# Adjacency product and layer norm: two product units and both DVE low parts in a step's first turn, Pool's root moved ahead

## The chip, the core and the metric

One NeuronCore of a Trainium2 chip runs the whole kernel. The metric is the device time of one execution in microseconds (us); lower is better.

## What is computed

```python
def adjacent_mat(adj):
    adj = adj + jnp.eye(adj.shape[0], dtype=adj.dtype)
    deg = jnp.sum(adj, axis=1)
    dinv = jnp.where(deg > 0, deg ** (-0.5), 0.0).astype(adj.dtype)
    return dinv[:, None] * adj * dinv[None, :]
adj = adjacent_mat((A_c + A_c.T) * 0.5)
y = Coefficient2 @ adj        # Coefficient2 = A_c = adj, 2048 x 2048
y = y @ x                     # x is 2048 x 512
out = layernorm(x + y)
```

All in float32. The kernel computes `x + A (D (S (D x)))`, where S = A + A^T + 2I (its factor 1/2 goes into the scales) and D is the diagonal of `dinv`. A row of x can be scaled only when the degree of its row is known, so degrees, scaling and the first product run together.

## The kernel before

The 2048 rows are NB = 16 blocks of 128; a matrix is a grid of 128 x 128 tiles. Each float32 operand is split into a high part (`_hi`, written by ACT with rounding to fp32r) and a low part (`_lo`, the difference, made by DVE), and each product tile is three matmuls of 128 x 512 (`passes`, L425 to L428). Three such matmuls on one tile are called a unit here (`multiply_unit`, L485).

**Steps.** The first phase, "the steps", goes over k = 0 to 15. Step k adds the block row k of A and the transposed block column k, from the diagonal to the right, in chunks of up to four tiles (`chunks_of`). For chunk i PE transposes the tiles of the column into one PSUM bank (`transpose_cols`, L456; one bank from step 2 on, so that the transposes of chunk i + 1 wait until DVE has read chunk i), and DVE adds them to the row in place and keeps the row sum (`add_chunk`, L718). Chunks are called c0, c1, c2 below. The last chunk of each row, its four last tiles, is the "lot", which has buffers of its own. Steps 2 and 3 have four chunks, steps 4 to 7 three, 8 to 11 two, step 12 one.

**Mirrors.** For steps 2 to 12, PE also transposes the summed row k - 1, chunk by chunk, into a second PSUM bank (`mirror`, L465), and ACT stores each (`store_mirrors`, L594). They are called m0 (the lot), m1, m2 and so on. All share one bank, so m2 waits for ACT's store of m1. Step 8 has three mirrors, the last with one tile.

**Degree and scaling.** At a step's end DVE makes the degree (`degrees`) from the row sum and from a column sum that PE makes out of `col_acc` (`col_sums`, L480, a matmul of one column, below "cs"). Pool makes `dinv` as a power (`invert_root`, L390). In the next step ACT stores m0 and then writes u_hi = x * dinv (`u_high`, L624), DVE writes the lot's low part (`lot_low`, L763) and u_lo (`u_low`, L775). Pool adds the row to the running column sums: `main_part`, the wide one, after u_low; and one tile of the next row (`accumulate(k + 1, k + 2, k + 3, s_near)`, "near sum"). It also adds 2I to a diagonal tile.

**Order of work.** Every engine runs its own program in the order written, and semaphores join them. PE's order in a step is set by the loop at L536: a turn does one chunk of columns, one mirror, and one unit of the product if one is ready by then (units of step k - 2, or others after all columns and mirrors). `col_sums(k)` stands at the end of the first turn. After the steps PE runs the rest of the product and then the second product, each with one matmul behind the other.

Of the kernel before, what the change touches and what calls it, by code (L numbers as in the profile page):

```python
def build(nc, x, adj, out):
# [6 lines left out]
    ALU = mybir.AluOpType  # L8
# [5 lines left out]
    NB = N // P  # L14
    G = 4
    NR = NB - G
# [28 lines left out]
    with ctx:  # L45
# [212 lines left out]
        def near_chunk(k):  # L258

            return chunk_at(k) + next(i for i, (b0, b1) in enumerate(chunks_of(k)) if b0 <= k + 1 < b1) + 1  # L260
# [5 lines left out]
        def main_part(k):  # L266
            return (k + 2, NR) if k + 2 < NR else None
# [106 lines left out]
        @block.gpsimd  # L374
        def _(pool):
            nc.gpsimd.memset(ident[:], 0.0).then_inc(s_const, 1)
            nc.gpsimd.memset(ones[:], 1.0).then_inc(s_const, 1)
            nc.gpsimd.memset(ident2[:], 0.0).then_inc(s_const, 1)
            nc.gpsimd.memset(mhalf[:], -0.5).then_inc(s_const, 1)
            pool.wait_ge(s_const, 4)  # L380
            for t, v in ((ident, 1.0), (ident2, 2.0)):
                nc.gpsimd.affine_select(out=t[:], in_=t[:], compare_op=ALU.not_equal, fill=v, base=0,
                                        pattern=[[-1, P]], channel_multiplier=1).then_inc(s_ident, 1)
            pool.wait_ge(s_ident, 2)

            def accumulate(k, b0, b1, signal):
                nc.gpsimd.tensor_tensor(col_acc[:, b0 - 1:b1 - 1], col_acc[:, b0 - 1:b1 - 1], row(k, b0, b1),
                                        ALU.add).then_inc(signal, 1)

            def invert_root(k):  # L390
                pool.wait_ge(s_safe, k + 1)
                nc.gpsimd.tensor_tensor(deg_pow[:, k:k + 1], deg_safe[:, k:k + 1], mhalf[:],
                                        ALU.pow).then_inc(s_pow, 1)
                pool.wait_ge(s_pow, k + 1)
                pool.wait_ge(s_pos, k + 1)
                nc.gpsimd.tensor_tensor(dinv[:, k:k + 1], deg_pow[:, k:k + 1], deg_pos[:, k:k + 1],
                                        ALU.mult).then_inc(s_dinv, 1)

            for k in range(NB):
                invert_root(k)  # L400
                if k >= 1 and main_part(k):
                    pool.wait_ge(s_ul, k + 1)
                    pool.wait_ge(s_wlo, k + 1)
                    accumulate(k, *main_part(k), s_cb)
                if k + 1 < NB - 1:
                    pool.wait_ge(s_add, near_chunk(k + 1))
                    pool.wait_ge(s_ca, last_parts(k + 1))
                    pool.wait_ge(s_cb, main_parts(k + 1))
                    pool.wait_ge(s_near, k + 1)
                    accumulate(k + 1, k + 2, k + 3, s_near)  # L410
                if 1 <= k < NR:
                    diag = store[:, k, k - 1]
                    nc.gpsimd.tensor_tensor(diag, diag, ident2[:], ALU.add).then_inc(s_diag, 1)

            def rstd_of(q, j):
                pool.wait_ge(s_veps, q + 1)
                nc.gpsimd.tensor_tensor(rstd[:, j:j + 1], var_eps[:, j:j + 1], mhalf[:], ALU.pow).then_inc(s_rstd, 1)  # L417

            with pool.Fori(0, NB // 2) as i:
                for j in range(2):  # L420
                    rstd_of(2 * i + j, j)

        @block.tensor
        def _(pe):
# [94 lines left out]
            for k in range(1, NB):  # L519
# [7 lines left out]
                if k > NR:  # L527
# [4 lines left out]
                    multiply_rest(0, [t])  # L532
                    mirror_corner(k - 1)
                    multiply_rest(0, range(t + 1, t + CB))
                first = k <= NR
                while cols_left or mirrors_left or units_left:  # L536
                    if cols_left:
                        i, (b0, b1) = cols_left.pop(0)
                        if k < HALVED and i == 2:
                            pe.wait_ge(s_tail[k - 1], 16)  # L540
                            pe.wait_ge(s_in[k], 32)
                        transpose_cols(k, i, b0, b1)
                    if mirrors_left:
                        n, (i, b0, b1) = mirrors_left.pop(0)
                        mirror(k - 1, n, i, b0, b1)
                    if units_left and (units_left[0][0] < k - 1 or k == 1 or not cols_left and not mirrors_left):
                        multiply_unit(*units_left.pop(0))
                    if first:
                        col_sums(k)
                        first = False  # L550
            multiply_rest(0, range(CB * (NB - NR - 1), NB - 1))
            for unit in units[done_by(NB - 1):]:
                multiply_unit(*unit)
# [157 lines left out]
        def _(dve):  # L711
# [82 lines left out]
            for k in range(NB):  # L794
                n = len(chunks_of(k))
                for i, (b0, b1) in enumerate(chunks_of(k)):
                    add_chunk(k, i, b0, b1)
                    if k == 1 and i == 0:
                        first_low(0)
                    if 2 <= k < NR and i == 0:  # L800
                        lot_low(k - 1)
                    if 2 <= k < NR and i == 1:
                        u_low(k - 1)
                degrees(k)
                if k == 0:
# [124 lines left out]
```

## Time and profile before

| what | value |
|---|---|
| time, median of 3 runs | 405.88 us (405.76 to 406.12) |
| profiled execution, its own time | 405.41 us |
| its span, first to last instruction | 403.6 us |
| mean granted TensorE clock | 0.998 |
| busy: PE / PE weight loads / DVE / ACT / POOL | 97% / 81% / 60% / 29% / 13% |

The time lies 1.8 us above the span. PE is busy nearly all the time, but its ends are modelled and consecutive matmuls overlap in the records, so a short idle of PE shows best as the distance of two starts. All rows below come from the profiled execution.

### The profile page before, as it was taken

The numbers are of one execution on the slowest core, as the hardware profiler recorded it, in microseconds if no ns is written. First come the engines' busy times: TensorE is split into PE (matmuls) and PEld (weight loads), VectorE is DVE, ScalarE is ACT, GpSimd is POOL, SyncE is SP. The second block draws the span as 40 slices with busy tenths as digits, with TensorE's granted clock in tenths as the row PEclk, the third lists the DMA queues.
The fourth block names the chain that finished last, engine by engine and source line by source line (L and its number), as shares of the span: only waits on it lengthen the run. The fifth ranks groups of instructions, "written<-read, shape, count | busy, mean of one in ns | idle before, by whom it ended". The sixth has DMA issues, their size and how long they took to land.

```text
span 403.6 us, 5561 instructions
## 1 busy us (share of the span) xinstructions
PE 392.1 (97%) x1881; PEld 325.8 (81%) x1881; DVE 241.8 (60%) x472; ACT 116.3 (29%) x202; POOL 52.6 (13%) x92
## 2 busy tenths in 40 slices
PE   7988999999999999999999999999999999999994
PEld 7877887878888888888888888888888888888883
DVE  1777879864532622222663367777778778877742
ACT  1555445532332422211222211211222222221200
POOL 1155755631000000000000000000000000000000
PEclk9999999999999999999999999999999999999999
DMA  7999765440037761262322455555655666645300
GB/s 233 341 339 345 191 206 172 137 122 4 0 71 164 166 139 38 49 158 52 105 54 53 109 136 147 138 147 132 154 142 144 156 156 155 151 130 147 92 26 26
DMA packets 68481, 54.76 MB, mean 136 GB/s; under 512 B 3696, under 2 KB 56816, under 8 KB 68464
## 3 DMA queue, kind: packets, MB, share of 16 engines
q1 hardware_dynamic: 68464, 54.54, 51.5%
q8 instruction: 10, 0.16, 0.2%
q14 instruction: 7, 0.06, 0.0%
HBM read 41.94 MB, written 4.19 MB: 114 GB/s over the span
## 4 chain that ended last, share of the span: by engine, by line
issue 73%; PE 18%; SPq 3%; DMA 2%; DVE 2%; POOL 1%; POOLq 0%; ACT 0%; DVEq 0%
PE ps L426 4%; PE ps L428 4%; PE ps L427 4%; PE ps L462 3%; PE ps L470 2%; DMA lots_s<-adj 2%; POOL rstd L417 1%; SPq L319 1%; SPq L325 1%; SPq L304 0%; DVE store L718 0%; SPq L301 0%; PE ps L483 0%; DVE col_acc L742 0%; DVE lots_s L718 0%
## 5 line engine op out<-in xcount | busy, mean ns | idle before, releaser
L699 ACT ACTIVATE w_hi<-store 128x512 fp32r<-128x512 f32 x64 | 39.8, 632 | 122.9 <-DVE store L848 122.9
L426 PE MATMUL ps<-u_hi,w_hi 128*128 128x512 f32 x176 | 69.6, 395 | 0.0
L428 PE MATMUL ps<-u_hi,store_lo 128*128 128x512 f32 x176 | 68.5, 389 | 0.0
L427 PE MATMUL ps<-u_lo,w_hi 128*128 128x512 f32 x176 | 68.5, 389 | 0.0
L848 DVE STREAM_TRANSPOSE store<-store 128x512 f32<-128x512 f32 x64 | 65.6, 1072 | 0.0
L790 DVE SCALAR_TENSOR_TENSOR z_raw<-ps,dinv_half,z_raw 128x512 fp32r<-128x512 f32 x16 | 11.9, 750 | 73.2 <-ACT z_raw L645 73.2
L426 PE MATMUL ps<-z,w_hi 128*128 128x512 f32 x128 | 49.8, 389 | 0.0
L427 PE MATMUL ps<-z,w_hi 128*128 128x512 f32 x128 | 49.8, 389 | 0.0
L428 PE MATMUL ps<-z,store_lo 128*128 128x512 f32 x128 | 49.8, 389 | 0.0
L426 PE MATMUL ps<-store_lo,w_hi 128*128 128x512 f32 x128 | 49.8, 389 | 0.0
L427 PE MATMUL ps<-store_lo,w_hi 128*128 128x512 f32 x128 | 49.8, 389 | 0.0
L428 PE MATMUL ps<-store_lo 128*128 128x512 f32 x128 | 49.8, 389 | 0.0
L417 POOL TENSOR_TENSOR rstd<-var_eps,mhalf 128x1 f32<-128x1 f32 x16 | 8.8, 547 | 287.4 <-DVE var_eps L898 287.4
L854 DVE TENSOR_TENSOR store_lo<-store,w_hi 128x512 fp32r<-128x512 f32 x64 | 43.2, 682 | 2.5 <-ACT w_hi L699 2.5
L428 PEld LDWEIGHTS ps<-u_hi,store_lo 128*128 128x128 f32 x176 | 33.0, 188 | 7.0
L426 PEld LDWEIGHTS ps<-u_hi,w_hi 128*128 128x128 f32 x176 | 33.1, 188 | 6.5
L427 PEld LDWEIGHTS ps<-u_lo,w_hi 128*128 128x128 f32 x176 | 33.1, 188 | 6.3
L645 ACT ACTIVATE z_raw<-ps,dinv_half 128x512 fp32r<-128x512 f32 x16 | 10.9, 689 | 85.5 <-PE ps L428 75.0
L891 DVE TENSOR_TENSOR y_out<-ps,x_res 128x512 f32<-128x512 f32 x16 | 11.1, 692 | 35.0 <-PE ps L428 35.0
L428 PEld LDWEIGHTS ps<-z,store_lo 128*128 128x128 f32 x128 | 24.0, 188 | 5.1
L427 PEld LDWEIGHTS ps<-store_lo,w_hi 128*128 128x128 f32 x128 | 24.1, 188 | 5.0
L426 PEld LDWEIGHTS ps<-store_lo,w_hi 128*128 128x128 f32 x128 | 24.0, 188 | 5.0
(88 smaller groups left out, 560.0 us busy)
## 6 DMA issues: line engine op xcount, KB each, us to landing
store<-adj SPq DMA_DIRECT2D x71, 256.0 KB, 4.5
u_x<-x SPq DMA_DIRECT2D x16, 256.0 KB, 5.1
z<-z_raw SPq DMA_DIRECT2D x32, 128.0 KB, 2.3
store_lo<-z_raw SPq DMA_DIRECT2D x32, 128.0 KB, 2.3
x_res<-x SPq DMA_DIRECT2D x16, 256.0 KB, 2.6
out<-y_out SPq DMA_DIRECT2D x16, 256.0 KB, 2.0
lots_s<-adj SPq DMA_DIRECT2D x13, 256.0 KB, 4.4
col_slot<-adj SPq DMA_DIRECT2D x6, 448.0 KB, 7.1
```

What stands on the lines that cost most here:

```text
L417: nc.gpsimd.tensor_tensor(rstd[:, j:j + 1], var_eps[:, j:j + 1], mhalf[:], ALU.pow).then_inc(s_rstd, 1)
L426: nc.tensor.matmul(out_, hi, mov_hi, start=first, stop=False)
L427: nc.tensor.matmul(out_, hi, mov_lo, start=False, stop=False)
L428: return nc.tensor.matmul(out_, lo, mov_hi, start=False, stop=last)
L462: last = nc.tensor.transpose(tp[bank_of(k, i)][:, b - b0], src[:, 0], ident[:])
L470: last = nc.tensor.transpose(tp[1][:, b - b0], row(k, b, b + 1)[:, 0], ident[:])
L645: nc.scalar.activation(z_raw[:, n % 2, 0], src, ACT.Copy, scale=dinv_half[:, m:m + 1]).then_inc(s_zh, 1)
L699: nc.scalar.activation(w_hi2(j)[:, CB * g:CB * g + CB], turned[j][:, CB * g:CB * g + CB], ACT.Copy).then_inc(s_hi2, 1)
L790: nc.vector.scalar_tensor_tensor(z_raw[:, n % 2, 1], src, dinv_half[:, m:m + 1], z_raw[:, n % 2, 0], ALU.mult, ALU.subtract).then_inc(s_zl, 1)
L848: nc.vector.transpose(turned[j][:, CB * g:CB * g + CB].rearrange("p t (q u) -> p u t q", u=NS), strips[j][:, :, g].rearrange("p u (t b) -> ...
L854: nc.vector.tensor_tensor(w2_lo[j][:, tiles], turned[j][:, tiles], w_hi2(j)[:, tiles], ALU.subtract).then_inc(s_lo2, 1)
L891: nc.vector.tensor_tensor(y_out[:, j], acc2[j], x_res[:, j], ALU.add).then_inc(s_res, 1)
```

## The change

Four things move; no instruction is added or removed.

PE: in steps 2 to 11, a step's first turn may take two units, its second turn none, later turns one as before. By the rule of which unit is ready, steps 2 and 3 have no second unit for their first turn, so that a unit moves in steps 4 to 11. `col_sums(k)` moves from the first turn to the end of the second in steps 2 to 12.

DVE: in steps 2 to 11, `u_low(k - 1)` moves from behind the add of c1 to behind `lot_low(k - 1)`, ahead of the add of c1.

Pool: in steps 1 to 11 the near sum of row k, the one that `col_sums(k + 1)` needs, stands behind the root of step k and not ahead of it, with the diagonal behind it and the wide sum last. For steps 12 to 14 it keeps its place ahead of the root.

```diff
--- before.py
+++ after.py
@@ -396,21 +396,25 @@
                 nc.gpsimd.tensor_tensor(dinv[:, k:k + 1], deg_pow[:, k:k + 1], deg_pos[:, k:k + 1],
                                         ALU.mult).then_inc(s_dinv, 1)
 
+            def sum_next(k):
+                pool.wait_ge(s_add, near_chunk(k))
+                pool.wait_ge(s_ca, last_parts(k))
+                pool.wait_ge(s_cb, main_parts(k))
+                pool.wait_ge(s_near, k)
+                accumulate(k, k + 1, k + 2, s_near)
+
             for k in range(NB):
+                if NR <= k < NB - 1:
+                    sum_next(k)
                 invert_root(k)
+                if 1 <= k < NR:
+                    sum_next(k)
+                    diag = store[:, k, k - 1]
+                    nc.gpsimd.tensor_tensor(diag, diag, ident2[:], ALU.add).then_inc(s_diag, 1)
                 if k >= 1 and main_part(k):
                     pool.wait_ge(s_ul, k + 1)
                     pool.wait_ge(s_wlo, k + 1)
                     accumulate(k, *main_part(k), s_cb)
-                if k + 1 < NB - 1:
-                    pool.wait_ge(s_add, near_chunk(k + 1))
-                    pool.wait_ge(s_ca, last_parts(k + 1))
-                    pool.wait_ge(s_cb, main_parts(k + 1))
-                    pool.wait_ge(s_near, k + 1)
-                    accumulate(k + 1, k + 2, k + 3, s_near)
-                if 1 <= k < NR:
-                    diag = store[:, k, k - 1]
-                    nc.gpsimd.tensor_tensor(diag, diag, ident2[:], ALU.add).then_inc(s_diag, 1)
 
             def rstd_of(q, j):
                 pool.wait_ge(s_veps, q + 1)
@@ -532,7 +536,7 @@
                     multiply_rest(0, [t])
                     mirror_corner(k - 1)
                     multiply_rest(0, range(t + 1, t + CB))
-                first = k <= NR
+                turn = 0
                 while cols_left or mirrors_left or units_left:
                     if cols_left:
                         i, (b0, b1) = cols_left.pop(0)
@@ -543,11 +547,12 @@
                     if mirrors_left:
                         n, (i, b0, b1) = mirrors_left.pop(0)
                         mirror(k - 1, n, i, b0, b1)
-                    if units_left and (units_left[0][0] < k - 1 or k == 1 or not cols_left and not mirrors_left):
-                        multiply_unit(*units_left.pop(0))
-                    if first:
+                    for _ in range(1 if k == 1 or k >= NR or turn > 1 else 2 - 2 * turn):
+                        if units_left and (units_left[0][0] < k - 1 or k == 1 or not cols_left and not mirrors_left):
+                            multiply_unit(*units_left.pop(0))
+                    if k <= NR and turn == (k > 1):
                         col_sums(k)
-                        first = False
+                    turn += 1
             multiply_rest(0, range(CB * (NB - NR - 1), NB - 1))
             for unit in units[done_by(NB - 1):]:
                 multiply_unit(*unit)
@@ -799,7 +804,6 @@
                         first_low(0)
                     if 2 <= k < NR and i == 0:
                         lot_low(k - 1)
-                    if 2 <= k < NR and i == 1:
                         u_low(k - 1)
                 degrees(k)
                 if k == 0:
```

PE's program in step 5, before, from the second tile of the first chunk. Rows of L462 are columns, L470 mirrors, L426 to L428 a unit, L483 the column sum.

```order
L462 MATMUL ps<-ident,col_slot_56 128x128 x3
L470 MATMUL ps<-ident,lots_s_61 128x128 x4
L426 MATMUL ps<-u_hi,lots_r_63 128x512
L427 MATMUL ps<-u_lo,lots_r_63 128x512
L428 MATMUL ps<-u_hi,lots_r_63 128x512
L483 MATMUL ps<-ones,col_acc 128x1
L462 MATMUL ps<-ident,col_slot_56 128x128 x3
L470 MATMUL ps<-ident,store 128x128 x3
L426 MATMUL ps<-u_hi,lots_r_63 128x512
L427 MATMUL ps<-u_lo,lots_r_63 128x512
L428 MATMUL ps<-u_hi,lots_r_63 128x512
L462 MATMUL ps<-ident,col_slot_56 128x128 x4
```

The same place in the changed kernel, where four lines more stand above the code (L466, L474, L430 to L432, L487).

```order
L466 MATMUL ps<-ident,col_slot_56 128x128 x3
L474 MATMUL ps<-ident,lots_s_61 128x128 x4
L430 MATMUL ps<-u_hi,lots_r_63 128x512
L431 MATMUL ps<-u_lo,lots_r_63 128x512
L432 MATMUL ps<-u_hi,lots_r_63 128x512
L430 MATMUL ps<-u_hi,lots_r_63 128x512
L431 MATMUL ps<-u_lo,lots_r_63 128x512
L432 MATMUL ps<-u_hi,lots_r_63 128x512
L466 MATMUL ps<-ident,col_slot_56 128x128 x3
L474 MATMUL ps<-ident,store 128x128 x3
L487 MATMUL ps<-ones,col_acc 128x1
L466 MATMUL ps<-ident,col_slot_56 128x128 x4
```

The second unit (the three rows behind the second mirror) has moved ahead of the second chunk, and the column sum behind the second mirror, so that between the end of the second chunk and the third there are one mirror and the column sum.

DVE's program in step 5, before: L718 adds a chunk, L763 is the lot's low part, L775 is u_lo.

```order
L718 SCALAR_TENSOR_TENSOR store,part_sum<-ps,store 128x512
L763 TENSOR_TENSOR lots_r_63<-lots_s_61,lots_r_63 128x512
L718 SCALAR_TENSOR_TENSOR store,part_sum<-ps,store 128x384
L775 SCALAR_TENSOR_TENSOR u_lo<-u_x,dinv,u_hi 128x512
L718 SCALAR_TENSOR_TENSOR lots_s_61,part_sum<-ps,lots_s_61 128x512
L725 TENSOR_REDUCE row_sum<-part_sum 128x1
```

The same place in the changed kernel.

```order
L723 SCALAR_TENSOR_TENSOR store,part_sum<-ps,store 128x512
L768 TENSOR_TENSOR lots_r_63<-lots_s_61,lots_r_63 128x512
L780 SCALAR_TENSOR_TENSOR u_lo<-u_x,dinv,u_hi 128x512
L723 SCALAR_TENSOR_TENSOR store,part_sum<-ps,store 128x384
L723 SCALAR_TENSOR_TENSOR lots_s_61,part_sum<-ps,lots_s_61 128x512
L730 TENSOR_REDUCE row_sum<-part_sum 128x1
```

The low part u_lo now stands ahead of the add of the second chunk.

Pool's program from the wide sum of step 2 to the one of step 3, before: L392 and L396 are the root, L387 the sums, L413 the diagonal.

```order
L387 TENSOR_TENSOR col_acc<-col_acc,store 128x1024
L387 TENSOR_TENSOR col_acc<-col_acc,store 128x128
L413 TENSOR_TENSOR store<-store,ident_72 128x128
L392 TENSOR_TENSOR deg_pow<-deg_safe,mhalf 128x1
L396 TENSOR_TENSOR dinv<-deg_pow,deg_pos 128x1
L387 TENSOR_TENSOR col_acc<-col_acc,store 128x896
```

The same piece of the changed kernel.

```order
L387 TENSOR_TENSOR col_acc<-col_acc,store 128x1024
L392 TENSOR_TENSOR deg_pow<-deg_safe,mhalf 128x1
L396 TENSOR_TENSOR dinv<-deg_pow,deg_pos 128x1
L387 TENSOR_TENSOR col_acc<-col_acc,store 128x128
L413 TENSOR_TENSOR store<-store,ident_72 128x128
L387 TENSOR_TENSOR col_acc<-col_acc,store 128x896
```

The root's two rows now follow the wide sum at once; the near sum and the diagonal follow the root.

## Rows read from the trace of the kernel before

**Rows 1.** Windows view: us, PE, PEld, DVE, ACT, POOL busy, PEclk, DMA, GB/s.

```profile
200.00:300.00 100.00, 100.00 (x443) 82.80 (x442) 63.73 (x97) 23.50 (x39) 3.28 (x6) 1.00 0.50 121
```

**Rows 2.** Timeline, PE, steps 2, 3 and 9: start, length, what, [idle before].

```profile
23.79 0.41 PE L462 MATMUL ps<-ident,col_slot 128*128 128x128 f32 x2 [0.68 <-DMA lots_s<-adj]
...
31.75 0.30 PE L462 MATMUL ps<-ident,col_slot 128*128 128x128 f32 x1 [0.56 <-DVE store L718]
...
32.53 0.66 PE L462 MATMUL ps<-ident,col_slot 128*128 128x128 f32 x4
...
66.59 0.66 PE L462 MATMUL ps<-ident,col_slot 128*128 128x128 f32 x4 [0.64 <-DVE store L718]
```

**Rows 3.** Timeline, PE, ACT and DVE, step 5.

```profile
42.26 0.27 PE L462 MATMUL ps<-ident,store 128*128 128x128 f32 x1
...
43.33 0.60 ACT L597 ACTIVATE store<-ps 128x512 f32<-128x512 f32 x1 [1.52 <-PE ps L470]
...
43.52 0.69 DVE L763 TENSOR_TENSOR lots_r<-lots_s,lots_r 128x512 fp32r<-128x512 f32 x1
...
43.83 0.71 ACT L624 ACTIVATE u_hi<-u_x,dinv 128x512 fp32r<-128x512 f32 x1
...
43.96 0.52 PE L462 MATMUL ps<-ident,col_slot 128*128 128x128 f32 x3
...
44.52 0.56 DVE L718 SCALAR_TENSOR_TENSOR store<-ps,store 128x384 f32<-128x384 f32 x1 [0.32 <-PE ps L462]
...
45.01 0.75 DVE L775 SCALAR_TENSOR_TENSOR u_lo<-u_x,dinv,u_hi 128x512 fp32r<-128x512 f32 x1
...
45.35 0.60 PE L462 MATMUL ps<-ident,col_slot 128*128 128x128 f32 x4
```

**Rows 4.** Timeline, ACT in steps 2 and 3; ACT, DVE and PE in step 7.

```profile
22.23 0.72 ACT L624 ACTIVATE u_hi<-u_x,dinv 128x512 fp32r<-128x512 f32 x1
...
30.09 0.71 ACT L624 ACTIVATE u_hi<-u_x,dinv 128x512 fp32r<-128x512 f32 x1
...
55.21 0.60 ACT L597 ACTIVATE store<-ps 128x512 f32<-128x512 f32 x1 [1.93 <-PE ps L470]
...
56.23 0.72 ACT L624 ACTIVATE u_hi<-u_x,dinv 128x512 fp32r<-128x512 f32 x1 [0.42 <-POOL dinv L396]
...
56.99 0.75 DVE L775 SCALAR_TENSOR_TENSOR u_lo<-u_x,dinv,u_hi 128x512 fp32r<-128x512 f32 x1 [0.50 <-ACT u_hi L624]
...
57.00 0.60 PE L462 MATMUL ps<-ident,col_slot 128*128 128x128 f32 x4
```

**Rows 5.** Waits view: who waited for whom, total us, times, longest.

```profile
ACT u_hi L624 <- POOL dinv L396: 6.5, 8, 1.7
```

**Rows 6.** Timeline, PE, step 8: last chunk's mirror, and the one behind it.

```profile
61.99 0.49 PE L470 MATMUL ps<-ident,store 128*128 128x128 f32 x3
...
63.15 0.30 PE L470 MATMUL ps<-ident,store 128*128 128x128 f32 x1
```

**Rows 7.** Timeline, PE, POOL and DVE, end of step 8 and step 9.

```profile
63.63 1.01 POOL L387 TENSOR_TENSOR col_acc<-col_acc,store 128x384 f32<-128x384 f32 x1 [2.45 <-DVE u_lo L775]
...
63.99 0.27 PE L462 MATMUL ps<-ident,store 128*128 128x128 f32 x1
...
64.04 1.15 DVE L742 TENSOR_TENSOR col_acc<-col_acc,lots_s 128x512 f32<-128x512 f32 x1
...
65.98 0.55 DVE L718 SCALAR_TENSOR_TENSOR store<-ps,store 128x384 f32<-128x384 f32 x1
```

**Rows 8.** Timeline, DVE, end of step 1: the column sum over the lot.

```profile
20.78 0.68 DVE L742 TENSOR_TENSOR col_acc<-col_acc,lots_s 128x512 f32<-128x512 f32 x1
```

**Rows 9.** Timeline, PE and DVE, step 12.

```profile
81.47 0.28 PE L483 MATMUL ps<-ones,col_acc 128*128 128x1 f32 x2
...
81.92 0.22 DVE L733 TENSOR_SCALAR deg<-ps,row_sum 128x1 f32<-128x1 f32 x1
...
84.59 0.50 PE L426 MATMUL ps<-u_hi,lots_r 128*128 128x512 f32 x1
```

## The prediction

> **What bounds the kernel now.** I read the windows first, to see where PE has air at all. From 200 to 300 us PE is busy 100.00 of 100 us, with 443 matmuls, 0.226 us each [rows 1]. The rest of the product and the second product are bound by PE alone, and the change moves nothing in them. So what PE loses or gains in the steps is lost or gained in the end. A unit is three such matmuls; in the steps I take 0.69 for it.
>
> Next, PE's timeline in the steps, for its waits. They are few. Step 2 waits 0.68 for a load ahead of c2, step 3 0.56 for DVE ahead of c2, step 9 0.64 for DVE ahead of c1 [rows 2]. Steps 4 to 7 show none ahead of c2, and step 5 stands for them. The last tile group ahead of c2 runs into it without an idle in the record, at 45.35 [rows 3]. That is the place the change touches.
>
> Then who stands behind whom there. c2's transposes go into the bank that DVE's add of c1 must have emptied. In step 5 c1 starts on PE at 43.96, DVE adds it from 44.52 to 45.08 and turns to u_lo from 45.01; PE, after c1's mirror and a unit, comes to c2 at 45.35, 0.27 after the add's end [rows 3]. The unit is what covers the add, and DVE's u_lo runs beside c2.
>
> **The change, part by part.**
>
> *u_lo ahead of c1's add.* u_lo needs u_high, and ACT does that only after it has stored m0: store at 43.33, u_high at 43.83, 0.50 later [rows 3]. Nothing in the change moves m0 or ACT's order. So u_lo can't start before about 0.76 after u_high's start (56.23 to 56.99, [rows 4]), takes 0.75, the next DVE instruction starts 0.07 before its end (45.08 against 45.01, [rows 3]), the add takes A, and PE starts 0.06 after the add's end (65.98 + 0.55 = 66.53, PE at 66.59, [rows 2, 7]). From the start of u_high to c2 that makes 0.76 + 0.75 - 0.07 + A + 0.06 = 1.50 + A. A is 0.69 for a chunk of four tiles (step 2 to 4), 0.56 for three (step 5), and by these two about 0.42 for two and 0.28 for one. The work that PE has ahead of c2 is the same in amount as before (two columns, two mirrors, two units, a column sum), so without the wait c2 would come when it came.
>
> - Step 2: u_high at 22.23 [rows 4], c2 possible at 24.42, before 23.79 [rows 2]: 0.63.
> - Step 3: 30.09 gives 32.28 against 31.75. Here c3 counts, since it was already behind u_lo and started at 32.53 [rows 2]. Now: c2 from 32.28, one tile, 0.30, its add 0.28, 0.06: 32.92, later by 0.39.
> - Step 5: 43.83 + 1.50 + 0.56 = 45.89 against 45.35: 0.54. Step 4 has the same pattern: taken at 0.54.
> - Step 7: Pool's root was late, so that ACT waited 0.42 [rows 4]. With the root early (below) u_high follows the store of 55.21 by 0.50: 55.71 + 1.50 + 0.28 = 57.49 against 57.00: 0.49. Step 6 likewise: 0.50.
>
> Together 0.63 + 0.39 + 0.54 + 0.54 + 0.50 + 0.49 = 3.09. Each can be smaller, down to 0.3, if c2 was held a little by something else already; and 0.65 if m0's store comes later. Below zero there is nothing, since c2 had no DVE wait in steps 4 to 7.
>
> *The unit that left turn two.* In steps 4 to 7 its going is in the sums above (where u_lo binds, not the missing cover). In step 8 there are two chunks, and what follows m1 is m2, which waits for ACT's store of m1. Before, m1 to m2 took 1.16 (61.99 to 63.15) with a unit of 0.69 between [rows 6]. Without it the store still takes its time: m1 to m2 stays about 1.1, with only the column sum (0.14) in it. PE did 0.69 of work there and does 0.14, having already waited some 0.1: 0.45 lost. Steps 9 to 11 have no third mirror; there the unit missing in turn two costs nothing, as three or more units of steps before follow at once.
>
> *The second unit in turn one.* In steps 2 to 8 it covers nothing that waited. In step 9 it does. Before, c0 to c1 took 63.99 to 66.59 = 2.60 [rows 2, 7]. In step 5 the same piece took 43.96 - 42.26 = 1.70 [rows 3], and step 9 has one tile (0.11) less, so 1.0 was waiting, for an add on DVE that came at the end of step 8's backlog (lot sum at 64.04, panel low part, add at 65.98 [rows 7]). Now c0 to c1 holds 1.59 + 0.69 - 0.14 = 2.14, with step 9 starting 0.45 later: c1 possible at 66.58 by PE. By DVE: step 8's add of c1 now stands behind u_lo, which puts the lot sum at about 64.18; if the piece from it to the add takes 1.94 as before, the add ends at 66.67 and PE starts at 66.73; if it is faster, PE binds. c1 comes when it came, and 0.55 less work lies behind it. Against the 0.45 of delay brought into the step, that is -0.95 (bounds -0.85 and -1.0).
>
> *Pool.* The root goes ahead of near sum and diagonal; ACT's waits for dinv, 6.5 us over 8 times [rows 5], shrink. They were no waits of PE. Their worth is that u_high can follow m0's store at all in steps 6, 7 and 9 to 11; it is in the sums above. The near sum now comes behind the root, yet PE asks for it one chunk later: hidden by the second unit and c1.
>
> The wide sum starts with u_lo's end, some 0.5 earlier in a step. In the trace the lot sum on DVE took 1.15 with a wide sum beside it (63.63 to 64.64, [rows 7]) and 0.68 in step 1, when Pool had not begun its wide sums [rows 8]. The wide sum now tends to be over before the lot sum; gains on DVE up to 0.5 per step lie beside PE's units and count only at step 9, where they are within the bounds given.
> The Trainium skill (GPSIMD Engine Reference, Key points) says that GpSimd shares its SBUF interfaces with VectorE and contends with DVE instructions that have two SBUF inputs; the two rows agree. By that rule u_lo and the lot's low part, both with two SBUF inputs, could be hit instead, if Pool were busy beside them; it would be up to another 0.5 a step.
> I don't take that, because Pool stands idle, waiting for u_lo, while DVE makes it (2.45 ahead of the wide sum [rows 7]).
>
> *The column sum at the second turn.* In steps 2 to 11 the degree needs it only after the last chunk. In step 12, with one chunk, it matters: cs ran at 81.47 and DVE took the degree at 81.92; the unit that needs u_lo(11), at the end of this chain, started at 84.59, where cs, 0.14, and the four units between (2.77) would have let it start at 84.38 [rows 9]. So the chain had no slack. cs comes a unit later (0.69); the old chain had some 0.15 between cs's end (81.75) and the degree, so +0.55; with less contention on DVE beside it I take 0.50 (0.2 to 0.6).
>
> **Sum.** 3.09 + 0.45 - 0.95 + 0.50 = 3.09 us. Against the profiled execution 405.41 + 3.1 = 408.5; the median before is 0.47 above it, so 409.0 in terms of the median.
>
> **The rivals.**
>
> - *Absorbed.* The six waits ahead of c2 come out at half, say because the add of c1 begins before u_lo's last part or m0's store comes sooner. 1.5 + 0.3 - 1.0 + 0.2 = +1.0 down to nothing if they are nearly gone: 405.9 to 406.7. For it: the handover times are from single rows. Against: each of them appears in two steps alike.
> - *Faster.* The point is u_lo's place: if u_high runs early enough that u_lo is finished when c1's transposes end, c2 waits for nothing and the gain of step 9 stands, with parts of steps 2 and 3. It decides if the waits of steps 2 to 8 stay below 0.15 each. At most the waits of [rows 2] come back, 0.68 + 0.56 + 0.64 = 1.9; about 404.6. Against it: u_high ended at 44.54 in step 5, at which time the changed PE is just starting c1 (43.96 + 0.69 - 0.14 = 44.51), and 1.4 of DVE work follow where 0.9 of PE's do.
> - *A second wait in each step.* Column sum and degree late in steps 8 to 11 as well, which puts DVE's backlog ahead of the next step's c1: 0.5 each in three or four steps, so 410.6 or so. For it: step 9 had just that backlog. Against: cs is ready 0.6 after c1's end, DVE's add of c1 takes 0.69.
> - *Contention on u_lo*, the rule above, 0.3 to 0.5 in six steps: 411.
>
> **How the numbers follow.** My forecast 0.76 (408.0 to 409.9 its own range); absorbed 0.09; faster 0.07; second wait or contention 0.08. A difference of over 0.2% is 0.8 us, about what can be told from no change. Slower takes the forecast, the heavier cases and a part of absorbed: 0.86. Same: 0.07. Faster: 0.07. The range for 8 in 10: down to 407.7, since three of the six waits may be at their lower bound, and up to 410.2 for the heavier cases.
>
> **What the profile of the changed kernel would show.** PE idle 0.3 to 0.6 ahead of c2 in steps 3 to 7, released by DVE's add (L723); in step 8 ahead of the one-tile mirror, released by ACT; nothing ahead of c1 in step 9; some 0.6 to 0.7 ahead of the unit of step 12. u_low right behind the lot's low part, itself waiting for ACT. ACT's waits for dinv gone in steps 3 to 8. I am wrong if PE shows no wait ahead of c2, if u_high starts before m0's store ends, or if new waits stand ahead of c0 or c1 in steps 9 to 11.

## The result, and the profile after

The changed kernel takes 409.38 us (median of 6 runs, 409.10 to 410.72) against 405.86 us before: ratio 1.0089, 95% interval 1.0078 to 1.0100, so slower by 3.5 us. It lies in the range 407.7 to 410.2, 0.4 above the predicted 409.0.

The page of the changed kernel, its span, the busy time of PE and DVE, and PE's granted clock in 40 slices:

```profile
span 408.9 us, 5561 instructions
PE 394.1 (96%) x1881; PEld 327.6 (80%) x1881; DVE 239.8 (59%) x472; ACT 116.6 (29%) x202; POOL 53.4 (13%) x92
...
PEclk9989999999999999999999999999999999999998
```

The profiled execution is the slowest of the six, with its own time 410.72. In one stretch of it the granted clock was below full. The window from 20 to 35 us of this kernel, columns as in [rows 1]:

```profile
20.00:35.00 15.00, 11.95 (x67) 9.66 (x65) 9.20 (x28) 6.59 (x12) 7.85 (x10) 0.89 1.10 344
```

0.89 is the mean of the stretch; the matmuls in it tell more. PE in step 2, start and length:

```profile
27.70 0.63 PE L432 MATMUL ps<-u_hi,lots_r 128*128 128x512 f32 x1
28.12 0.63 PE L430 MATMUL ps<-u_hi,lots_r 128*128 128x512 f32 x1
...
30.41 0.40 PE L430 MATMUL ps<-u_hi,lots_r 128*128 128x512 f32 x1
30.64 0.39 PE L431 MATMUL ps<-u_lo,lots_r 128*128 128x512 f32 x1
```

Starts are 0.42 to 0.43 apart here and 0.23 apart again from 30.41 on. The longer distance is the lower of the two clock levels, 1.2 GHz, and it lasts for some 3.5 us. PE had waited 1.28 ahead of c2 (24.77, below) and then worked without a pause; the seven or eight matmuls lost some 1.6 us (step 2 took 10.39 here and 8.80 in experiment 5). The other five timed executions had spans of 407.3 to 407.9 against 408.9 and a mean clock of 0.997 to 0.999, so this is no part of the change's 3.5 us. The kernels below that have the same wait in step 2 (1.27 in one, 1.28 in another) had no such stretch in their records. What set it off stays open.

Step 5, the answer to [rows 3]. PE's columns and column sum, ACT's store of m0 and u_high, DVE's low parts and add:

```profile
46.04 0.27 PE L466 MATMUL ps<-ident,store 128*128 128x128 f32 x1
...
47.11 0.60 ACT L602 ACTIVATE store<-ps 128x512 f32<-128x512 f32 x1 [1.52 <-PE ps L474]
...
47.29 0.69 DVE L768 TENSOR_TENSOR lots_r<-lots_s,lots_r 128x512 fp32r<-128x512 f32 x1
...
47.60 0.72 ACT L629 ACTIVATE u_hi<-u_x,dinv 128x512 fp32r<-128x512 f32 x1
...
48.35 0.75 DVE L780 SCALAR_TENSOR_TENSOR u_lo<-u_x,dinv,u_hi 128x512 fp32r<-128x512 f32 x1 [0.38 <-ACT u_hi L629]
...
48.95 0.28 PE L487 MATMUL ps<-ones,col_acc 128*128 128x1 f32 x2
...
49.02 0.55 DVE L723 SCALAR_TENSOR_TENSOR store<-ps,store 128x384 f32<-128x384 f32 x1
...
49.64 0.66 PE L466 MATMUL ps<-ident,col_slot 128*128 128x128 f32 x4 [0.40 <-DVE store L723]
```

u_high follows the store by 0.49, u_lo follows u_high by 0.75 and waits for it, the add of c1 follows u_lo, and PE, done with the column sum at 49.23, starts c2 at 49.64. Before, c2 came 3.09 after the step's start; now 3.60.

Step 2, with Pool beside DVE:

```profile
22.17 0.89 POOL L387 TENSOR_TENSOR col_acc<-col_acc,store 128x128 f32<-128x128 f32 x1
23.02 0.45 POOL L413 TENSOR_TENSOR store<-store,ident 128x128 f32<-128x128 f32 x1
...
23.05 0.97 DVE L780 SCALAR_TENSOR_TENSOR u_lo<-u_x,dinv,u_hi 128x512 fp32r<-128x512 f32 x1 [0.31 <-ACT u_hi L629]
23.94 0.68 DVE L723 SCALAR_TENSOR_TENSOR store<-ps,store 128x512 f32<-128x512 f32 x1
...
24.77 0.41 PE L466 MATMUL ps<-ident,col_slot 128*128 128x128 f32 x2 [1.28 <-DVE store L723]
```

u_lo took 0.97 here, 0.75 in all steps from 3 to 8. Step 8's last mirror, then DVE's lot sum of step 8 and PE's c1 of step 9, the answers to [rows 6] and [rows 7]:

```profile
69.00 0.30 PE L474 MATMUL ps<-ident,store 128*128 128x128 f32 x1 [0.55 <-ACT store L602]
...
69.43 0.68 DVE L747 TENSOR_TENSOR col_acc<-col_acc,lots_s 128x512 f32<-128x512 f32 x1
...
71.99 0.60 PE L466 MATMUL ps<-ident,col_slot 128*128 128x128 f32 x4
```

The lot sum took 0.68 where it took 1.15, and c1 of step 9 has no idle ahead of it. Step 12, the answer to [rows 9]:

```profile
87.05 0.28 PE L487 MATMUL ps<-ones,col_acc 128*128 128x1 f32 x2
...
87.44 0.22 DVE L738 TENSOR_SCALAR deg<-ps,row_sum 128x1 f32<-128x1 f32 x1 [1.11 <-PE ps L487]
...
89.89 0.50 PE L430 MATMUL ps<-u_hi,lots_r 128*128 128x512 f32 x1 [0.39 <-DVE u_lo L780]
```

DVE waited 1.11 for the column sum. And the waits view, where [rows 5] had 6.5 us in 8 times:

```profile
ACT u_hi L629 <- POOL dinv L396: 1.3, 3, 0.6
```

The best single measure is the length of a step on PE, from the first column transpose of step k to that of step k + 1 (us; row by row from the timeline). For step 2 the changed kernel's 10.39 holds the stretch at the lower clock; 8.80 is the same step of experiment 5, which differs from the changed kernel only in step 12.

| step | 2 | 3 | 4 | 5 | 6 | 7 | 8 | 9 | 10 | 11 | 12 |
|---|---|---|---|---|---|---|---|---|---|---|---|
| before | 7.86 | 7.09 | 6.65 | 6.04 | 5.84 | 5.67 | 4.18 | 6.19 | 4.93 | 4.79 | 8.23 |
| changed | 8.80 | 7.69 | 7.25 | 6.61 | 6.36 | 6.13 | 4.69 | 5.20 | 5.00 | 4.78 | 8.61 |
| difference | 0.94 | 0.60 | 0.60 | 0.57 | 0.52 | 0.46 | 0.51 | -0.99 | 0.07 | -0.01 | 0.38 |

The sum is 3.65, and the median moved by 3.52. From the end of step 12 to the end of the span both records take 315.5 us, so nothing behind the steps has a part in the loss.

### The profile page after: what moved, and what is told of

It reads as the page before. It is cut to its first block, busy times and chain, and to the rows that moved or that the text cites. A ratio compares the mean times of both kernels' runs of the same rounds, so it can differ in the third digit from the quotient of the medians.

```text
span 408.9 us, 5561 instructions
## 1 busy us (share of the span) xinstructions
PE 394.1 (96%) x1881; PEld 327.6 (80%) x1881; DVE 239.8 (59%) x472; ACT 116.6 (29%) x202; POOL 53.4 (13%) x92
## 4 chain that ended last, share of the span: by engine, by line
issue 73%; PE 20%; DVE 3%; ACT 2%; POOL 2%; POOLq 0%; DVEq 0%
PE ps L430 4%; PE ps L432 4%; PE ps L431 4%; PE ps L466 3%; PE ps L474 2%; PE ps L436 2%; POOL rstd L421 1%; ACT u_hi L629 1%; DVE store L723 1%; DVE u_lo L780 1%; ACT store L602 1%; PE ps L447 1%; PE ps L457 0%; DVE lots_s L723 0%; PE ps L487 0%
## 5 line engine op out<-in xcount | busy, mean ns | idle before, releaser
L430 PE MATMUL ps<-u_hi,w_hi 128*128 128x512 f32 x176 | 69.5, 395 | 0.0
L432 PE MATMUL ps<-u_hi,store_lo 128*128 128x512 f32 x176 | 68.5, 389 | 0.0
L430 PE MATMUL ps<-z,w_hi 128*128 128x512 f32 x128 | 49.8, 389 | 0.0
L432 PE MATMUL ps<-z,store_lo 128*128 128x512 f32 x128 | 49.8, 389 | 0.0
L430 PE MATMUL ps<-store_lo,w_hi 128*128 128x512 f32 x128 | 49.8, 389 | 0.0
L432 PE MATMUL ps<-store_lo 128*128 128x512 f32 x128 | 49.8, 389 | 0.0
L432 PEld LDWEIGHTS ps<-u_hi,store_lo 128*128 128x128 f32 x176 | 33.0, 188 | 6.9
L430 PEld LDWEIGHTS ps<-u_hi,w_hi 128*128 128x128 f32 x176 | 33.1, 188 | 6.5
L431 PEld LDWEIGHTS ps<-store_lo,w_hi 128*128 128x128 f32 x128 | 24.1, 188 | 5.1
L430 PEld LDWEIGHTS ps<-z,w_hi 128*128 128x128 f32 x128 | 24.1, 188 | 5.0
L430 PE MATMUL ps<-u_hi,lots_r 128*128 128x512 f32 x64 | 27.7, 433 | 0.4 <-DVE u_lo L780 0.4
```

The source lines that it names most:

```text
L430: nc.tensor.matmul(out_, hi, mov_hi, start=first, stop=False)
L431: nc.tensor.matmul(out_, hi, mov_lo, start=False, stop=False)
L432: return nc.tensor.matmul(out_, lo, mov_hi, start=False, stop=last)
```

## The experiments

Theory A is the prediction's: u_lo, put ahead of the add of c1, stands behind m0's store and u_high, and c2 waits for the whole chain. Its rivals are named with each run. Times are medians beside the kernel before on the same chip (405.79 for 1 to 4, 405.98 for 5 to 8, 405.71 for 9 to 12).

### 1. Pool's order alone

The kernel before with the changed kernel's loop on Pool (`sum_next` behind `invert_root`), nothing else.

> The kernel before with Pool's new order alone (root ahead of near sum and diagonal). Theory A (the loss is the chain m0's store, u_high, u_lo, add of c1, ahead of c2): Pool's order is not in it; 405.9, within 0.4 either way. Since the column sum still stands in the first turn and now waits for a near sum behind the root, PE may wait ahead of it in step 2 and step 9, up to 0.8 each, against less DVE waiting in steps 9 to 12. Rival B (Pool's order is a part of the loss): 406.5 or more, and waits of PE that the before kernel has not, beyond these two places.

406.18, ratio 1.0012 (1.0003 to 1.0022): +0.4, as theory A had it. Where it waits, PE's rows:

```profile
23.25 0.38 PE L487 MATMUL ps<-ones,col_acc 128*128 128x1 f32 x2 [1.36 <-POOL col_acc L387]
...
67.48 0.38 PE L487 MATMUL ps<-ones,col_acc 128*128 128x1 f32 x2 [0.73 <-POOL col_acc L387]
```

Both are the column sum, in the first turn, waiting for a near sum that now stands behind the root. Step 2 is 8.89 long (before 7.86). Steps 9 to 12 together are 23.82 against 24.14. The wait of 0.73 in step 9 stands where the kernel before waited for DVE: the step is 6.16 long, before 6.19. So Pool's order costs where the column sum stays in the first turn, and gives some of it back late.

### 2. u_low's place alone

```diff
                     if 2 <= k < NR and i == 0:
                         lot_low(k - 1)
-                    if 2 <= k < NR and i == 1:
                         u_low(k - 1)
```

> The kernel before with u_low ahead of the add of c1 alone; PE keeps one unit in each turn and the column sum in the first. Theory A: the whole wait ahead of c2 in steps 2 to 7 is there, 0.5 to 0.65 each, and nothing of the gain of step 9; 405.9 + 3.1 to 3.9, so 409.0 to 409.8. Rival C (the loss is the missing unit in the second turn): a unit still covers the add, so at most 406.4.

409.39, ratio 1.0096 (1.0075 to 1.0118): +3.6, the whole loss of the changed kernel from one line. Step 5's c2:

```profile
48.32 0.65 PE L462 MATMUL ps<-ident,col_slot 128*128 128x128 f32 x4 [0.33 <-DVE store L718]
```

It waits although a unit of 0.69 still stands ahead of it. Steps 3 to 7 are 7.68, 7.25, 6.61, 6.37 and 6.11, within 0.02 of the changed kernel's. Rival C, that the unit taken out of the second turn is the loss, is out for these steps. Not all of the 3.6 is the wait ahead of c2: steps 2 to 7 grew by 3.45 in sum and steps 8 to 11 by 0.41, and step 12 shrank by 0.27. Step 9 kept a wait of 0.44 (5.75 long), and steps 10 and 11 got new ones.

### 3. PE's turns alone

The changed kernel's loop on PE (two units, none, and the column sum in the second turn), nothing else.

> The kernel before with PE's new turns alone; u_low stays behind the add of c1 and Pool as before. c1 comes 0.55 later to PE, so its add ends 0.35 (step 5) to 0.5 (step 4, four tiles) after the time at which c2 was started before, and less in steps 6 and 7 with their shorter chunks: 0.5 + 0.35 + 0.2 + 0.1. Step 8 loses 0.5 ahead of its one-tile mirror, step 12 loses 0.4, step 9 gains 0.5 to 0.9. Theory A: about +1.0 to +1.6, so 406.9 to 407.5. Rival C: all of it, 409.0 or more.

407.52, ratio 1.0043 (1.0026 to 1.0060): +1.7, a little over the 1.0 to 1.6 that was expected. Step 4 is 7.17, step 5 6.41, steps 6 and 7 6.08 and 5.87, step 8 4.70, step 12 8.66. So the missing cover is a loss of its own, +0.5, +0.4, +0.2, +0.2 in steps 4 to 7, that hides behind u_lo's longer wait when both are there: 1.7 and 3.6 don't add to 5.3.

### 4. u_high ahead of m0's store

The changed kernel with one edit on ACT:

```diff
             for k in range(NB):
-                if 1 <= k - 1 < NR:
-                    store_mirrors(k - 1, 0, 1)
                 if 2 <= k <= NR:
                     u_high(k - 1)
+                if 1 <= k - 1 < NR:
+                    store_mirrors(k - 1, 0, 1)
```

> The changed kernel with one edit on ACT: u_high ahead of the store of m0. Theory A: u_lo no longer stands behind m0's store, so the waits ahead of c2 fall from 0.55 to what the add of c1 alone asks, as in the kernel with PE's turns alone; 1.5 to 2.0 below the changed kernel, 407.4 to 407.9, and u_lo follows the lot's low part with no wait for ACT in steps 3 to 7. Rival C: u_lo's start doesn't matter, 409.2 to 409.5.

407.95 against 409.38 for the changed kernel, 0.05 above the range that was expected. DVE and PE in step 5:

```profile
45.26 0.69 DVE L768 TENSOR_TENSOR lots_r<-lots_s,lots_r 128x512 fp32r<-128x512 f32 x1
45.86 0.74 DVE L780 SCALAR_TENSOR_TENSOR u_lo<-u_x,dinv,u_hi 128x512 fp32r<-128x512 f32 x1
...
46.79 0.56 DVE L723 SCALAR_TENSOR_TENSOR store<-ps,store 128x384 f32<-128x384 f32 x1 [0.19 <-PE ps L466]
...
47.41 0.65 PE L466 MATMUL ps<-ident,col_slot 128*128 128x128 f32 x4 [0.21 <-DVE store L723]
```

u_lo follows the lot's low part with no wait, and the add of c1 now waits for PE's c1, not for u_lo. Steps 4 to 7 are 7.16, 6.42, 6.08 and 5.86, those of experiment 3 within 0.01. So in steps 4 to 7 it is the place of u_high behind m0's store that makes u_lo's early place costly. In steps 2 and 3 this experiment doesn't show it as cleanly: m1 of step 2 waited 0.80 for ACT, so that step 2 stayed at 8.80, and step 3 came down only to 7.22, where experiment 3 has 6.91.

### 5. Step 12's column sum back in the first turn

```diff
-                    if k <= NR and turn == (k > 1):
+                    if k <= NR and turn == (1 < k < NR):
                         col_sums(k)
```

> The changed kernel with the column sum of step 12 back in the first turn (those of steps 2 to 11 stay in the second). Theory A: the wait ahead of the unit that needs u_lo(11), 0.39 in the record, goes or shrinks to what it was; 0.4 to 0.7 below the changed kernel, 408.7 to 409.0. Rival D (something else, such as Pool's longer queue there, holds u_lo(11)): 409.3 or more, and the wait stays.

408.61 against 409.38, a little more than was expected (the two were not measured side by side; each above the kernel before that ran beside it, they are 2.6 and 3.5). Step 12 is 7.97 against 8.61, and in the record PE has no wait ahead of the unit that needs u_lo(11). It is shorter than the 8.23 of the kernel before. There DVE starts its add of step 12 1.11 after the step's start, behind a low part (the row before it on DVE); here it starts 0.64 after it. Experiments 1, 2 and 11, which also have the column sum of step 12 in the first turn, have the same 0.64 and steps of 7.96 to 7.98.

### 6. A second unit in step 9 alone

The kernel before, with the changed kernel's loop, and in it

```diff
-                    for _ in range(1 if k == 1 or k >= NR or turn > 1 else 2 - 2 * turn):
+                    for _ in range(2 - 2 * turn if k == 9 and turn < 2 else 1):
...
-                    if k <= NR and turn == (k > 1):
+                    if k <= NR and turn == 0:
```

> The kernel before with one edit: in step 9 alone the first turn has two units and the second none. Theory A: of the 0.9 that PE waits ahead of step 9's c1 a unit takes 0.6 to 0.7, no other wait appears above 0.2; 0.4 to 0.7 below before, 405.2 to 405.5. Rival E (the gain of step 9 in the changed kernel came from u_lo's or Pool's new place): 405.8 or more.

405.87, ratio 0.9996 (0.9987 to 1.0006): nothing, as rival E had it. The wait of step 9 fell from 0.64 to 0.17, and a new one came in step 10:

```profile
67.20 0.66 PE L462 MATMUL ps<-ident,col_slot 128*128 128x128 f32 x4 [0.17 <-DVE store L719]
...
72.04 0.66 PE L462 MATMUL ps<-ident,col_slot 128*128 128x128 f32 x4 [0.31 <-DVE store L719]
```

Steps 9 to 11 are 5.50, 5.39 and 5.04 against 6.19, 4.93 and 4.79. DVE's adds of the first chunks of steps 9 to 12 start at 66.60, 71.57, 76.83 and 81.62, which is 0.61 or 0.62 behind the kernel before (65.98, 70.95, 76.21, 81.01) in each. That is the 0.62 by which this record was already late at the start of step 3, for loads. So PE doesn't set the pace there. What does can be read from DVE's `deg_safe`, the value from which Pool makes the root, in steps 8 and 11. The first two rows are from the kernel before, the next two from this one, the last two from experiment 1:

```profile
63.91 0.15 DVE L736 TENSOR_SCALAR deg_safe<-deg 128x1 f32<-128x1 f32 x1
79.81 0.15 DVE L736 TENSOR_SCALAR deg_safe<-deg 128x1 f32<-128x1 f32 x1
...
64.52 0.15 DVE L737 TENSOR_SCALAR deg_safe<-deg 128x1 f32<-128x1 f32 x1
80.42 0.15 DVE L737 TENSOR_SCALAR deg_safe<-deg 128x1 f32<-128x1 f32 x1
...
65.04 0.15 DVE L740 TENSOR_SCALAR deg_safe<-deg 128x1 f32<-128x1 f32 x1
80.00 0.15 DVE L740 TENSOR_SCALAR deg_safe<-deg 128x1 f32<-128x1 f32 x1
```

Three steps take 15.90 in the kernel before and 15.90 here, and PE's steps 9 to 11 take 15.91 and 15.93. The pace is that of a loop through three other engines: DVE's degree, Pool's root, ACT's u_high, DVE's u_lo, and behind it the next degree; in steps 9 to 11 of the kernel before ACT waits 1.73, 1.10 and 1.47 for dinv. A unit more on PE is not in this loop. Pool's new order alone brings it down to 14.96. The prediction had put the gain of step 9 down to this unit.

### 7 and 8. Units of step k - 1 from the third turn on

Again the kernel before in the form of experiment 6, once without and once with its edit for step 9, and

```diff
-                        if units_left and (units_left[0][0] < k - 1 or k == 1 or not cols_left and not mirrors_left):
+                        if units_left and (units_left[0][0] < k - 1 or k == 1 or turn >= 2 or not cols_left and not mirrors_left):
```

> The kernel before with one edit on which unit is ready: from the third turn of a step a unit of step k - 1 may be taken while columns or mirrors are left. In step 4 a unit then stands between m2 and m3, where PE waits 0.94 for ACT, in step 3 one between c2, m2 and c3, in step 2 one ahead of m3. If waits of PE in the steps count in full, and a unit covers them: 1.1 to 1.5 below before, 404.3 to 404.8. If such a unit only moves the wait (to u_lo, made late): 405.8.

> Both edits together, the third turn's units and step 9's unit. They are at different places and should add: 1.6 to 2.0 below before, 403.8 to 404.3. If they share a cause, no better than the better of them.

404.98 both, ratios 0.9970 (0.9960 to 0.9980) and 0.9976 (0.9963 to 0.9988): less than was expected of either, and together no better than the first. In experiment 7 steps 3 and 4 became shorter, 6.65 and 5.90; steps 5 and 6 longer, 6.49 and 6.11. PE in step 5 of experiment 7, m2:

```profile
45.27 0.63 PE L470 MATMUL ps<-ident,store 128*128 128x128 f32 x4 [0.26 <-ACT store L598]
```

ACT was late with m1, because it stood in u_high waiting for dinv (8.3 us in sum, 6.5 before). PE came early, and Pool's chain didn't. Of the 1.2 gained in steps 3 and 4, 0.7 went there. That leaves 0.5 in this record, and the medians have 1.0. A part of the rest may be step 2: it took 7.32 in experiment 8 and 7.74 in experiment 6, while in experiment 7 a wait of 1.15 for a load stood in it (7.84). This was not tried by itself.

### 9 and 10. The changed kernel with one part undone

Experiment 9 has Pool's old order, experiment 10 u_low's old place.

> The changed kernel with Pool's old order; PE's turns and u_low's place are the new ones. The kernel before with step 9's second unit alone was no faster: the wait of 0.9 in step 9 came back as 0.31, 0.45 and 0.29 in steps 9, 10 and 11. Theory F (in steps 9 to 12 of the kernel before it is DVE, slowed by Pool beside it and held by a late dinv, that sets the pace, and Pool's new order lifts that): waits of PE of 0.4 to 1.0 in sum come back in steps 9 to 11, 409.8 to 410.4. Theory G (u_lo's early place and the units lift it, Pool's order nothing): 409.2 to 409.5, no wait of PE in steps 9 to 11.

> The changed kernel with u_low back behind the add of c1; Pool's new order and PE's turns stay. Beside the kernel with PE's turns alone (407.5) it differs by Pool's order. Theory F: its 0.46 in step 9 goes, 406.8 to 407.2. Theory G: 407.4 to 407.6 and the 0.46 stays.

Experiment 9: 409.33, as the changed kernel, which theory G had. But the step lengths don't bear G out. Steps 9 to 12 took 24.05 in sum against 23.59, 0.46 more, as theory F has it, with a wait of 0.30 ahead of c1 in step 11 (by the distance of two starts, 0.53 where 0.23 is usual) and a step 12 of 8.67. Step 2 was 0.21 shorter, 8.59 against 8.80, since u_lo took its usual time there:

```profile
23.20 0.75 DVE L776 SCALAR_TENSOR_TENSOR u_lo<-u_x,dinv,u_hi 128x512 fp32r<-128x512 f32 x1 [0.31 <-ACT u_hi L625]
```

The two should leave +0.25, which the medians, 0.05 apart, don't show and at this scatter could hide. Experiment 10: 407.11 against 407.52 for PE's turns alone, 0.4 less by Pool's order, near F; the 0.46 ahead of step 9's c1 became 0.19 (both by the distance of starts).

### 11. Pool's order with step 9's unit

Pool's new order, `turn == (1 < k < NR)` for the column sum, and the units of experiment 6.

> The kernel before with Pool's new order, the column sum in the second turn in steps 2 to 11, and two units in the first turn of step 9 alone; u_low stays. Theory F: DVE no longer sets the pace in steps 9 to 12, so the second unit's cover is worth its full size: 0.7 to 1.0 below before, 404.9 to 405.3, waits of PE in steps 9 to 12 of 0.4 or less in sum. Theory G: 405.7 or more, as with the unit alone.

404.53, ratio 0.9969 (0.9957 to 0.9981): 1.2 below before, 0.4 more than was expected, where the same unit without Pool's order gave nothing. Steps 9 to 12 took 23.18 in sum. The column sum's later place is new here as well, so this run doesn't tell what the unit gives and what that place gives.

### 12. What helped, together

Experiment 11, with the third turn's units of experiment 7, two units in the first turn in steps 9 to 11, and

```diff
-                    if 2 <= k < NR and i == 1:
+                    if 2 <= k < NR and i == (k < 9):
                         u_low(k - 1)
```

> What helped, put together, and nothing of what cost: Pool's new order; the column sum in the second turn in steps 2 to 11; two units in the first turn and u_low ahead of the add of c1 in steps 9 to 11 alone, where no third chunk waits; and from the third turn on units of step k - 1. The third turn's units gave 1.0, but with new waits of 0.42 and 0.20 for ACT in steps 5 and 6 behind a late dinv, which Pool's order should lift; with the 0.9 of steps 9 to 12 it should be 2.0 to 2.5 below before, 403.5 to 404.0. If the parts don't add: 404.5 to 405.0.

403.09, ratio 0.9935 (0.9922 to 0.9949), 2.6 below before, 0.4 more than was expected, and some 6.3 below the changed kernel. Steps 3 to 6 are 6.48, 5.85, 6.05 and 5.89: the third turn's gain of steps 3 and 4 stays and step 5 no longer pays for it. PE's longest wait left in steps 2 to 12 is that ahead of c2 of step 3, which waits for the add of c1:

```profile
31.53 0.30 PE L466 MATMUL ps<-ident,col_slot 128*128 128x128 f32 x1 [0.44 <-DVE store L723]
```

## Why the prediction was right, and where a step was off

The table tells by what is in a kernel where the gain of the later steps comes from. The first two columns are PE's step lengths in sum. Steps 9 to 12 also hold what the late column sum costs in step 12, and leave out what step 8 lost; steps 8 to 11 leave out the first and hold the second. The third column is the loop of experiment 6, from DVE's `deg_safe` of step 8 to that of step 11.

| kernel | steps 9 to 12, us | steps 8 to 11, us | loop, us |
|---|---|---|---|
| before | 24.14 | 20.09 | 15.90 |
| unit in step 9 (6) | 24.17 | 20.12 | 15.90 |
| PE's turns (3) | 24.19 | 20.23 | 15.95 |
| u_low (2) | 24.27 | 20.50 | 15.53 |
| PE's turns and u_low (9) | 24.05 | 20.07 | 15.53 |
| Pool's order (1) | 23.82 | 20.01 | 14.96 |
| PE's turns and Pool's order (10) | 23.89 | 19.95 | 14.84 |
| all three: the changed kernel | 23.59 | 19.67 | 14.59 |
| all three, column sum of step 12 first (5) | 22.99 | 19.70 | 14.63 |
| Pool's order, column sum later, unit in step 9 (11) | 23.18 | 19.23 | 14.12 |

**u_lo ahead of c1's add** (predicted 3.09 in steps 2 to 7). Right in mechanism: experiments 2 and 4 show it from both sides in steps 4 to 7, and experiment 2 in steps 2 and 3. The size is 3.69. Steps 4 to 7 were 0.54, 0.54, 0.50, 0.49 and measured 0.60, 0.57, 0.52, 0.46. Step 3 was mis-sized, 0.39 for 0.60: I followed c3, but m3 stood behind it, waiting for ACT's store of m2, and m2 comes after c2, so the whole delay of c2 passed on. Step 2 was mis-sized, 0.63 for 0.94. A part, 0.21, is u_lo at 0.97: I had said that Pool stands idle while DVE makes u_lo, and that fails in step 2, where the near sum and the diagonal, moved behind a root that ends at 22.20, run into it. Another 0.09 is the last handover: the add of c1 ends at 24.62 and PE starts c2 at 24.77, 0.15 later, where I had taken 0.06 from a row of step 9. It is 0.16 in steps 3 and 4 and 0.07 in steps 5 to 7, so this is also the 0.06 by which step 4 came out longer. The program has two more waits ahead of c2 in steps 2 to 4; whether they are the reason was not tried.
The Trainium skill's rule (GPSIMD Engine Reference, Key points), that GpSimd contends with DVE instructions that have two SBUF inputs, agrees with this row, 0.97 beside Pool's diagonal and 0.75 with Pool's old order.

**The unit that left turn two** (0.45). Step 8 lost 0.51. That it costs nothing in steps 4 to 7 beside u_lo's wait is right, and experiment 3 shows what stands there without u_lo: 0.2 to 0.5 a step.

**The second unit in turn one** (-0.95). Steps 9 to 11 gave -0.93, and the size is right by luck. This step of the prediction failed: the unit was to cover the wait. Experiment 6 has just that unit, and steps 8 to 11 stay as they were (20.12 for 20.09). The -0.93 has two parts. About 0.5 of it is what step 8 had lost just before: with PE's turns and u_low but Pool's old order (experiment 9) steps 8 to 11 are 20.07, so step 8's loss is given back and nothing gained. The other 0.4, from 20.07 to 19.67, is Pool's order. The wait showed in step 9, but what lay behind it was the loop over DVE, Pool and ACT, with the lot sum at 1.15 and 0.88 beside Pool, the panel's low part at 0.95, and u_lo behind a late dinv. Pool's order takes 0.94 out of the loop alone, 1.11 beside PE's turns and 0.94 beside PE's turns and u_low. Alone it gives PE only 0.08 of that in steps 8 to 11, since the column sum in the first turn then waits for Pool (0.73 in step 9 of experiment 1). Whether the later column sum is enough or the unit is needed too, and how much of the 0.94 is the earlier root and how much the shorter DVE work, no run here separates.

**Pool** (nothing of its own). This was wrong, as the 0.4 above shows. ACT's waits for dinv went as forecast, none in steps 3 to 8. In the changed kernel Pool's order gives 0.46 in steps 9 to 12 and costs 0.21 in step 2 (experiment 9). I had counted the first only within the bounds of the unit's term, and the second only as a rival.

**Step 12's column sum** (0.50). Step 12 grew by 0.38 against before; undone, it is 0.64 shorter (experiment 5). The wait ahead of the unit is 0.39, where 0.6 to 0.7 was named.

**The rivals.** Absorbed and faster are out: none of steps 2 to 7 grew by less than its forecast, but for step 7 by 0.03. A second wait in steps 8 to 11 did not come; the degree there had the column sum in time. Contention on u_lo came in step 2 alone. PE's waits ahead of c2 are 1.21 in step 3 and 0.52, 0.40, 0.38 and 0.37 in steps 4 to 7, where the prediction named 0.3 to 0.6: for step 3 it left out the 0.56 that stood there before. Two of the rivals' times don't follow from their sums: absorbed, at +1.0, gives 406.9 and not 406.7, and faster, at 1.9 below, gives 404.0 and not 404.6. Neither touches the forecast.

Sum of the terms: 3.69 + 0.51 - 0.93 + 0.38 = 3.65, against 3.09 predicted. Nearly all of the difference is steps 2 and 3 (0.52 together).

## What to carry to other kernels

A wait that shows in one place of a pipelined loop can be the pace of other engines over several rounds. Put one piece of cover there, as in experiment 6, and look whether the wait comes back a round later; if so, measure the round of the other engines and shorten that first. Before moving a step ahead of another on an engine, ask what the moved step itself waits for at its new place, through all engines: here, in step 5, u_high could start only 0.49 after m0's store and u_lo only 0.75 after that (48.35 for a store at 47.11), and everything put behind u_lo inherited that. A reorder is best tried part by part: parts of this one together gave 1.2 us (experiment 11, with the column sum of step 12 left in its place and the second unit in step 9 alone), and in the whole that was hidden under a loss of 3.6 from one line.

## What the runs showed that was not expected

The stretch at half clock, 3.5 us long behind a wait of 1.28, in one execution of six of the changed kernel; experiment 9's record has a wait of 1.27 at the same place and no such stretch. One of experiment 2's four timed executions, 410.82 at a mean clock of 0.991 against 409.09 to 409.54 at 0.996 to 0.999, looks like another. Loads in steps 1 and 2 are not steady from run to run: the first column of step 2 waited 0.39 for one in experiment 6 (step 1 6.05 long) and not at all in the kernel before (5.51). The wait for a load ahead of c2 of step 2 was 0.68 in the kernel before and between 0.31 (experiments 11 and 12) and 1.15 (experiment 7) in others, so step 2 is the least steady of the step lengths; in the changed kernel that c2 waits for DVE.

Pool's power on a column of 128 by 1 took 0.54 or 0.55 in steps 2 to 8 of the kernel before and 0.98 or 0.99 in steps 1 to 10 of the changed kernel; that takes back some of the earlier root. Two of the later ones of the kernel before took 1.07 and 0.99. In each long case the power started while a DVE instruction with two SBUF inputs was running, and it ended 0.40 to 0.42 after that one's end. Step 9 of the kernel before:

```profile
71.30 0.68 DVE L763 TENSOR_TENSOR lots_r<-lots_s,lots_r 128x512 fp32r<-128x512 f32 x1
71.31 1.07 POOL L392 TENSOR_TENSOR deg_pow<-deg_safe,mhalf 128x1 f32<-128x1 f32 x1
```

DVE's ends at 71.98, Pool's at 72.38. Pool's 128x128 adds that start inside such a DVE instruction end 0.31 to 0.33 after it, as the 0.89 in step 2 above does. It holds the other way too: a DVE instruction of 512 columns that was held up by a Pool add ended 0.54 to 0.56 after the end of Pool's, the lot sum of 1.15 at 65.19 after the wide sum's 64.64, and u_lo of 0.97 at 24.02 after the diagonal's 23.47. So in these rows neither of the two ran slowly beside the other: each waited for the other to finish. What such a meeting costs depends on how long the other still has to run. Powers that had started before DVE's instruction (at 55.32 and 66.33 in the kernel before) took 0.55 and held up nothing.
